# Weights laid out by contraction rows on the host, and the block that turned them removed

## The edit

The host hands over gate, up, down, the projections' weights, `wo` and the routed weights by contraction rows, `w2` turned, and gate's and up's scales and A factors side by side. The block `weights` is gone. The widening of the integers runs on VectorE between the pairs of the first block, the cutting of the two B factors on GpSimd there; down's low-rank product and its addition stand at the head of the gated block. The first block has four buffers `y` instead of two, its loops are written out, and the statistics of its first four tiles stand ahead of the product of `w1` and `w2`. The projections' weights are loaded in the gated block straight to their place.

```diff
+def load_gated_weights(sp, m, dram, GB, UB, down_scale):
+    for k in range(PARTS):
+        sp.dma_start(GB[k * RANK:(k + 1) * RANK, :], dram["gate_B"]).then_inc(m.low_in, 16)
+        sp.dma_start(UB[k * RANK:(k + 1) * RANK, :], dram["up_B"]).then_inc(m.low_in, 16)
...
 # setup_and_sparse, SyncE
+            for c in range(DC):
+                sp.dma_start(W1[:, c * D:(c + 1) * D], dram["w1"][c * P:(c + 1) * P, :]).then_inc(w_in[c], 16)
+                sp.dma_start(W2T[:, c * D:(c + 1) * D], dram["w2T"][c * P:(c + 1) * P, :]).then_inc(w_in[c], 16)
...
+            load_gated_weights(sp, m, dram, GB, UB, down_scale)
+            sp.dma_start(up_q, dram["up_qT"]).then_inc(m.up_in, 16)
+            sp.dma_start(m.i32(DOWNQ_AT, IT * D), dram["down_qT"]).then_inc(m.down_in, 16)
             sp.wait_ge(attn0_ready, DC)
+            sp.dma_start(gate_q, dram["gate_qT"]).then_inc(m.gate_in, 16)
 # GpSimd
+            def cut_factor(B, rest, at, step):
+                first, second = low_factors(m, at)
+                if step == 0:
+                    alone(pool.tensor_copy(second, B))
+                    alone(pool.tensor_copy(first[one, :], B[one, :]))
+                elif step == 1:
+                    alone(pool.tensor_tensor(out=rest, in0=B, in1=second, op=ALU.subtract))
+                elif step == 2:
+                    alone(pool.tensor_copy(first[two, :], rest[two, :]))
+                    alone(pool.tensor_copy(first[three, :], rest[three, :]))
+                elif step == 3:
+                    alone(pool.tensor_copy(second[two, :], rest[two, :]))
+                    alone(pool.tensor_tensor(out=first[three, :], in0=rest[three, :], in1=first[three, :], op=ALU.subtract))
+            for u in range(TILES // 2):
                 for p in range(2):
                     pool.wait_ge(stats_ready, u * 2 + p + 1)
                     branch_rstd(pool, m, pool_seq, p).then_inc(branch_rstd_ready, 1)
+                if u == 2:
+                    pool.wait_ge(m.low_in, 16 * LOW_LOADS)
+                if 2 <= u < 6:
+                    pool.wait_ge(branch_rstd_ready, u * 2 + 2)
+                    cut_factor(GB, gate_rest, GATE_LOW_AT, u - 2)
+                    cut_factor(UB, up_rest, UP_LOW_AT, u - 2)
 # TensorE
-            pe.wait_ge(weights_in[0], 16)
-            pe.wait_ge(consts_ready, 2)
             for dc in range(DC):
-                for tc in range(DC):
-                    last = pe.transpose(m.banks[dc][:, tc * P:(tc + 1) * P], W2[:, tc * D + dc * P:tc * D + (dc + 1) * P], m.ident)
-                last.then_inc(w2_turned, 1)
...
+                pe.wait_ge(w_in[dc], 32)
+                for sc in range(DC):
                     last = pe.matmul(m.banks[4 + sc][:, :], W1[:, dc * D + sc * P:dc * D + (sc + 1) * P],
                                      W2T[:, dc * D:(dc + 1) * D], start=dc == 0, stop=dc == DC - 1)
...
 # VectorE
+            dve.sem_inc(added, Y)                      # Y = 4
+            def widen(W, q, ready, c):
+                if c == 0:
+                    dve.wait_ge(ready, 16)
+                dve.tensor_scalar(out=W[:, c * INNER:(c + 1) * INNER], in0=q[:, c * INNER:(c + 1) * INNER],
+                                  scalar1=-Q_ZERO, scalar2=None, op0=ALU.add)
+            def widen_down(i):
+                if i == 0:
+                    dve.wait_ge(m.down_in, 16)
+                at = DOWNQ_AT + i * D
+                dve.scalar_tensor_tensor(out=m.f32(at, D), in0=m.i32(at, D), scalar=-Q_ZERO, in1=down_scale,
+                                         op0=ALU.add, op1=ALU.mult)
+            x_statistics(0)
...
+            for c in range(1, 4):
+                x_statistics(c)
+            for u in range(TILES // 2):
                 for p in range(2):
                     dve.wait_ge(gelu_ready, u * 2 + (p + 3))
+                    branch_stats(dve, m, dve_seq, p, y[(u * 2 + p) % Y]).then_inc(stats_ready, 1)
+                if u == 2:
+                    dve.wait_ge(m.low_in, 16 * LOW_LOADS)
+                    dve.tensor_scalar(out=m.scales, in0=m.scales, scalar1=Q_STEP, scalar2=None, op0=ALU.mult)
+                    dve.tensor_scalar(out=down_scale, in0=down_scale, scalar1=Q_STEP, scalar2=None, op0=ALU.mult).then_inc(scaled, 1)
+                if 2 <= u < 4:
+                    for c in range(2 * (u - 2), 2 * (u - 1)):
+                        widen(WU, up_q, m.up_in, c)
+                if u == 3:
+                    dve.wait_ge(scaled, 1)
+                if 3 <= u < 7:
+                    for i in range(3 * (u - 3), min(3 * (u - 2), IT)):
+                        widen_down(i)
+                if 4 <= u:
+                    widen(WG, gate_q, m.gate_in, u - 4)
                 for p in range(2):
                     dve.wait_ge(branch_rstd_ready, u * 2 + p + 1)
+                    branch_add(dve, m, dve_seq, p, y[(u * 2 + p) % Y], u * 2 + p).then_inc(added, 1)
-def load_small_weights(sp, m, dram):
-def weights(nc, m, s, dram):
...
 # gated, TensorE
+            def down_low(i):
+                if i >= len(product_bank):             # five banks
+                    pe.wait_ge(wd_ready, i - len(product_bank) + 1)
+                r = rows(i)
+                pe.matmul(product_bank[i % len(product_bank)][0:r, :], m.f32(DAT_AT + i * P, P)[0:RANK, 0:r], m.f32(DB_AT, D)[0:RANK, :],
+                          start=True, stop=True).then_inc(product_made, 1)
+            for i in range(IT):
+                down_low(i)
             for t in range(G):
                 turn(0, t)
             low_t(0)
+            pe.wait_ge(wd_ready, IT)
             over_groups(pe, group)
 # gated, VectorE
+            for i in range(IT):
+                r = rows(i)
+                dve.wait_ge(product_made, i + 1)
+                dve.tensor_tensor(out=m.f32(WD_AT + i * D, D)[0:r, :], in0=product_bank[i % len(product_bank)][0:r, :],
+                                  in1=m.f32(WD_AT + i * D, D)[0:r, :], op=ALU.add).then_inc(wd_ready, 1)
             x_parts(0, dve_seq)
...
 # output, TensorE and ScalarE: turns and copies of wo, lora_A, Wr, lora_B
-            for c in range(n_weights):
...
-        for stage in (setup_and_sparse, weights, gated, project, attention, output, routed):
+        for stage in (setup_and_sparse, gated, project, attention, output, routed):
```

More of the change, by code:

```diff
@@ L63 @@
 SLOT = IT * D
[L64 to L69, removed]
+UPQ_AT, DOWNQ_AT, GATEQ_AT = REG, REG + SLOT, REG + 2 * SLOT
+WD_AT, HT_AT, WQKV_AT = DOWNQ_AT, UPQ_AT, GATEQ_AT
+WU_AT = GATEQ_AT + 3 * DC * D
+WG_AT = WU_AT + DC * INNER // 2
+ATTN0_AT = WG_AT + DC * INNER // 2
+GATE_LOW_AT = ATTN0_AT + DC * D
+UP_LOW_AT = GATE_LOW_AT + INNER
+BOTH_A_AT = UP_LOW_AT + INNER
+WORK = BOTH_A_AT + DC * 2 * RANK
+GATED_WORDS = 12800
+DAT_AT = WORK + GATED_WORDS
+DB_AT = DAT_AT + INNER
 V_AT = REG
@@ L131, in __init__ @@
         self.shift = self.f32(c, TILES); c += TILES
-        self.scales = self.f32(c, 2 * IT + DC); c += 2 * IT + DC
+        self.scales = self.f32(c, 2 * IT); c += 2 * IT
         self.zero16 = self.f32(c, TILES); c += TILES
@@ L222, with low_factors @@
 BRANCH_ADD_STEPS = 5
+def low_factors(m, at):
+    return m.bf16(at, INNER)[0:TRIPLE, :], m.bf16(at + INNER // 2, INNER)[0:TRIPLE, :]
+TRIPLE = 3 * RANK
+LOW_LOADS = 11
+def load_gated_weights(sp, m, dram, GB, UB, down_scale):
+    for k in range(PARTS):
+        sp.dma_start(GB[k * RANK:(k + 1) * RANK, :], dram["gate_B"]).then_inc(m.low_in, 16)
+        sp.dma_start(UB[k * RANK:(k + 1) * RANK, :], dram["up_B"]).then_inc(m.low_in, 16)
+    sp.dma_start(m.f32(DB_AT, D)[0:RANK, :], dram["down_B"]).then_inc(m.low_in, 16)
+    sp.dma_start(m.f32(DAT_AT, INNER)[0:RANK, :], dram["down_AT"]).then_inc(m.low_in, 16)
+    sp.dma_start(m.f32(BOTH_A_AT, DC * 2 * RANK), dram["both_A"]).then_inc(m.low_in, 16)
+    sp.dma_start(m.scales, dram["scales"]).then_inc(m.low_in, 16)
+    sp.dma_start(down_scale, dram["down_scale"].unsqueeze(0).to_broadcast([P, D])).then_inc(m.low_in, 16)
@@ L225, in setup_and_sparse @@
 def setup_and_sparse(nc, m, s, dram):
-    W2, W2T = m.f32(GATEQ_AT, DC * D), m.f32(GATEQ_AT + 2048, DC * D)
-    W1, MASK = m.f32(GATEQ_AT + 4096, DC * D), m.f32(GATEQ_AT + 6144, DC * D)
+    W2T, W1, MASK = (m.f32(GATEQ_AT + k * DC * D, DC * D) for k in range(3))
     attn0 = m.f32(ATTN0_AT, DC * D)
-    B_ROWS = 65
-    b2, b2_rest = m.f32(UP_LOW_AT, D)[0:B_ROWS, :], m.f32(UP_LOW_AT + D, D)[0:B_ROWS, :]
-    b2_parts, ones = m.bf16(UP_LOW_AT + 2 * D, D)[0:B_ROWS, :], m.bf16(UP_LOW_AT + 3 * D, P)[0:B_ROWS, :]
@@ L234, in setup_and_sparse @@
[L234 to L238, removed]
+    B_ROWS, Y = 65, 4
+    take = m.taker(WORK, DAT_AT)
+    xn, xT, y = [take(D) for _ in range(2)], [take(D) for _ in range(2)], [take(D) for _ in range(Y)]
+    cst, st16 = take(6 * P), take(6 * TILES)
+    b2, b2_rest = take(D)[0:B_ROWS, :], take(D)[0:B_ROWS, :]
+    b2_parts, ones = take(D, BF16)[0:B_ROWS, :], take(P, BF16)[0:B_ROWS, :]
@@ L239, in setup_and_sparse @@
```

(201 more changed lines are left out.)

191 lines of the change are left out of this document (removed), and 5 rows, old and new, of the table _NAMES.

## The program it belongs to

```python
def _qlinear(x, q, scale, A, Bm):                  # gate, up: 512 -> 1376; down: 1376 -> 512
    w = (q.astype(jnp.float32) - 7.5) * (scale * 0.005)[:, None]
    return jnp.einsum('bsh,oh->bso', x, w) + 0.02 * (x @ A @ Bm)       # rank 32

attn = jnp.einsum('ds,td->st', w1, w2) * sparse_mask
x = x + ln(gelu(ln(x) @ attn + b2))                                    # first block
g, u = _qlinear(ln(x), gate...), _qlinear(ln(x), up...)
x = x + ln(_qlinear(silu(g) * u, down...))                             # gated block
x = x + ln(sparse_attention(ln(x) @ wq.T, ... wk.T, ... wv.T) @ wo.T)
low = jnp.einsum('bsd,hrd->bshr', ln(x), A)
x = x + ln(2 * jnp.einsum('bshr,hor,bsh->bso', low, B, 8 * softmax(ln(x) @ Wr.T + br)))
```

## Baseline

| what | value |
|---|---|
| median of three runs | 1639.01 us |
| profiled execution: its time, its span | 1637.74 us, 1635.9 us |
| busy over the span: TensorE, VectorE, ScalarE, GpSimd | 1401.3, 1087.5, 827.3, 404.0 us |
| VectorE's first statistics of a pair in the first block | at 40.33 us |
| 34.5 to 110 us (pairs of the first block): TensorE, VectorE busy; granted clock | 67.28, 54.22 us; 0.97 |
| 110 to 178 us (block `weights`): TensorE, VectorE busy; granted clock | 46.39, 46.92 us; 0.58 |
| 178 to 205 us (head of the gated block): TensorE busy; granted clock | 21.37 us; 0.70 |
| 205 to 500 us (gated block): TensorE busy; granted clock | 288.88 us; 1.00 |
| output block: first turn of a weight, end of ScalarE's last copy of one | 1453.8, 1459.4 us |

### Its profile

The page is one execution under the profiler, slowest core; times in us unless marked ns, Lnnn a source line. Parts: engine busy times, 40 slices in busy tenths (PEclk is TensorE's granted clock), DMA queues, the critical chain, the costliest instruction groups (busy, mean ns, idle before and its releaser), DMA issues. The chain is left out here.

```text
span 1635.9 us, 36841 instructions
## 1 busy us (share of the span) xinstructions
PE 1401.3 (86%) x10713; PEld 748.6 (46%) x10809; DVE 1087.5 (66%) x3636; ACT 827.3 (51%) x1562; POOL 404.0 (25%) x1251
## 2 busy tenths in 40 slices
PE   6968699999999799489989898998989899977766
PEld 3434344444444355245545454554545455443344
DVE  4786454554544359778878787887878788814556
ACT  2423441423313057357767676776767677740043
POOL 2240000000000124233433343343333344301121
PEclk9985699999999999779989999998999899998988
DMA  9400000000000025621101111110111110011111
GB/s 363 114 0 1 0 1 1 0 0 0 0 0 1 3 72 168 180 84 36 36 7 33 38 36 37 36 36 7 36 34 36 37 36 12 8 46 38 26 39 64
DMA packets 77977, 69.62 MB, mean 43 GB/s; under 512 B 44438, under 2 KB 62870, under 8 KB 77788
## 3 DMA queue, kind: packets, MB, share of 16 engines
q1 hardware_dynamic: 77788, 67.32, 13.1%
HBM read 36.90 MB, written 19.92 MB: 35 GB/s over the span
## 5 line engine op out<-in xcount | busy, mean ns | idle before, releaser
L1481 DVE TENSOR_REDUCE arena<-bank 128x32 f32<-128x512 f32 (+3 forms) x768 | 396.0, 549 | 119.6 <-PE bank L1328 58.0
L1419 ACT ACTIVATE arena<-bank 128x512 f32<-128x512 f32 x576 | 335.7, 610 | 178.3 <-PE bank L1339 103.7
L1325 PE MATMUL bank<-arena 96*128 96x512 bf16 (+3 forms) x768 | 248.8, 348 | 27.1 <-issue 19.9
L1339 PE MATMUL bank<-arena 123*128 123x512 bf16 x576 | 225.4, 396 | 10.7 <-ACT arena L1419 7.2
L1358 PE MATMUL bank<-arena 128*32 128x128 f32 x4608 | 171.7, 277 | 12.6 <-ACT arena L1419 12.4
L754 PE MATMUL bank<-arena 128*128 128x512 f16 (+1 forms) x704 | 168.2, 382 | 0.0
L199 POOL TENSOR_TENSOR arena<-arena 128x1 f32<-128x1 f32 x64 | 12.3, 192 | 586.7 <-DVE arena L195 586.2
L1577 POOL TENSOR_SCALAR arena<-arena 128x128 bf16<-128x128 bf16 x384 | 144.2, 376 | 43.3 <-DVE arena L1527 19.1
L763 PE MATMUL bank<-arena 128*128 128x512 f32 (+1 forms) x352 | 152.7, 593 | 1.6 <-DVE arena L876 1.6
L815 ACT ACTIVATE arena<-bank 128x512 f32<-128x512 f32 (+1 forms) x88 | 52.5, 597 | 174.0 <-PE bank L751 173.9
L1358 PEld LDWEIGHTS bank<-arena 128*32 128x32 f32 x4608 | 120.1, 110 | 43.0 <-ACT arena L1419 24.7
(11 more groups left out here) (217 smaller groups left out, 2298.8 us busy)
## 6 DMA issues: line engine op xcount, KB each, us to landing
arena<-qk_rows SPq DMA_DIRECT2D x16, 960.0 KB, 4.9
qk_rows<-arena SPq DMA_DIRECT2D x16, 768.0 KB, 4.1
arena<-arena SPq DMA_DIRECT2D x32, 256.0 KB, 2.8
arena<-in_x SPq DMA_DIRECT2D x4, 1024.0 KB, 12.4
out<-arena SPq DMA_DIRECT2D x16, 256.0 KB, 2.0
qk_rows<-arena SPq DMA_DIRECT2D x16, 192.0 KB, 4.7
arena<-in_down_q SPq DMA_DIRECT2D x1, 2752.0 KB, 16.6
arena<-in_up_q SPq DMA_DIRECT2D x1, 2560.0 KB, 18.7
```

Source lines behind the costliest of these rows:

```text
L1325: last = pe.matmul(bank[:, 0:k1 - k0], query_aug[st.slot][0:ROWS, h * P:(h + 1) * P], key_aug[st.p][0:ROWS, k0:k1], start=True, stop=not d ...
L1339: last = pe.matmul(bank[:, :], key_aug[st.p][0:KROWS, j * P:(j + 1) * P], query_aug[st.slot][0:KROWS, f * N:(f + 1) * N], start=True, stop ...
L1419: act.activation(probs[u % PROBS], back_bank[u % 2][:, :], ACT.Exp, scale=float(HD) ** -0.5).then_inc(probs_ready, 1)
L1481: dve.tensor_reduce(out=cm[:, h * 64 + k0 // CHUNK:h * 64 + k1 // CHUNK], in_=score_bank[bank_of_score(front, number)][:, 0:k1 - k0].rearr ...
```

## A guess before measuring

The kernel was taken as a row of blocks, each beginning when the one before ended. From 1639 us: -59 turning block, +11 first block, +3 gated head, -4 output gave 1590; 1592 was said, 8 times in 10 between 1580 and 1608.

## Timing with the edit

Run time went down by 2.7%.

The kernel after takes 1593.85 us (median of 4, 1593.21 to 1594.30) against 1637.93 us (median of 4) for the kernel before: a ratio of 0.9728, 95% interval 0.9711 to 0.9745, or 44 us less. The profiled execution took 1593.21 us with a span of 1591.4 us, 44.5 us less than before.

| stretch, by its end | before: us | after: us | change |
|---|---|---|---|
| first block, to VectorE's last instruction (111.27; 120.39) | 111.3 | 120.4 | +9.1 |
| turning block (to 170.70) | 59.4 | - | -59.4 |
| head of the gated block, to its first group's products (192.28; 153.88) | 21.6 | 33.5 | +11.9 |
| gated block and projections, to the attention's first score (699.9; 660.7) | 507.6 | 506.8 | -0.8 |
| attention, to its last turn of an output (1450.1; 1400.8) | 750.2 | 740.1 | -10.1 |

What follows compares the result with a forecast made beforehand.

Steps and rivals of the forecast that it cites:

- The block that turned and widened the weights: Between first and gated blocks: it holds the path from 111.60 to 170.70 us, and all 59.1 us go.
- the contention: First block: GpSimd cuts both factors beside VectorE's work, costing 8 us more in waits; the total also leans costly, 1590 to 1592.
- the output block's gain: Output block: it loses its turns of weights, 4 us less.
- The first block: Added VectorE work and waits beside GpSimd, against an earlier start of VectorE's loop: the block ends 11 us later.
- two terms: First block: VectorE's added work, some 12 us showing, and waits while GpSimd cuts both factors, 8 us more.
- VectorE's loop starts: First block: without TensorE's turn of w2 and with earlier first statistics, the loop starts about 9 us sooner.
- The added VectorE work: First block: widenings and scalings take about 18 us; with about 1 us of slack per pair, some 12 show.
- down's products at the head of the gated block: Eleven low-rank products take some 14 us, less 5.5 of waiting and some 5 of warming up: 3 us more.
- a wait for the normalised tiles: Head of the gated block: TensorE waited 5.5 us there (170.7 to 176.19), which the low-rank products would fill.
- warming up: Head of the gated block: some 5 us of TensorE's warming up would be taken over by the low-rank products.
- The feared case: First block: TensorE, waiting for VectorE every pair, falls to the lower clock; about 1648 us; chance of any slower kernel 0.03.

## Afterwards

### Why the prediction came out near, and which of its steps failed

**The main cause of the gain.** The block that turned and widened the weights, with all engines waiting for its end, is gone: 59.4 us of the path (111.27 to 170.70 us), forecast as 59. What remained of its work came back in part: the first block ends 9.1 us later and the head of the gated block is 11.9 us longer. That leaves 38 us of the 44; the attention, 10.1 us shorter, and the routed block, 5.1 us longer, make up most of the rest.

**The total.** 1592 us was forecast (a sum of 1590 with 2 laid on for the contention) and 1593.85 measured, but that it came out so near was luck, since misses of opposite sign met: the head of the gated block 9 us too cheap, the output block's gain 4 us too high and 5 us in the routed block unforeseen, against 10 us in the attention and 2 in the first block.

**The first block, +11 forecast, +9.1 measured: the right direction, but two terms wrongly sized in opposite directions.** VectorE's loop starts 10.7 us sooner (40.33 to 29.65), forecast 9. The added VectorE work was put at 18 us, of which 12 should show beside a slack of 1 us in a pair. With GpSimd's cutting of the low-rank factors left out the kernel took 1576.18 us, the widening takes 13.6 us and the scalings 0.6, and VectorE's loop is 73.2 us long (30.32 to 103.56); with widening and cutting moved behind the pairs the kernel took 1601.82 us and the eight pairs alone 68.8. So only some 5 us of the added work show: VectorE's own work in a pair is 7.17 us where TensorE takes 8.66, a slack of 1.5 us. The contention with GpSimd was put at 8 us; the cutting makes the loop 17.5 us longer (90.7 instead of 73.2), and that is its size. Together the two terms are some 22 us, forecast 20, and the eight pairs by themselves are at least 2 us shorter than before (70.9). The loops are written out and there are four buffers instead of two; which of these shortened VectorE's own pair was not tried.

**The step that failed: down's products at the head of the gated block, +3 forecast, +11.9 measured.** It was argued that the clock would rise under down's eleven low-rank products, so that they take 14 us, that 5.5 us of them fall into a wait for the normalised tiles, and that they take over 5 us of warming up, for which no row was named. The granted clock stayed at 0.50 through all 19.1 us of them, 1.74 us each, although TensorE had no gap there. The wait was 5.0 us, near the forecast. Of the warming up nothing was saved: behind the products the turns of the first tiles, the eight passes of the first low-rank matmul and the first eight of the first group took 3.83, 5.38 and 3.33 us, and 3.88, 5.53 and 3.17 with the products left out. Without the products and their additions the kernel took 1580.73 us, 13.1 less.

**The output block, -4 forecast, -0.3 measured.** The turns of the weights had stood in a time in which the first gathered tiles were still on their way: the first tile's turn came 1.3 us sooner after the attention's last, no more, because it waited for its DMA, and the first products then ran longer (9.10 us for 16 passes, before 7.13), at a granted clock of 0.72 over that first tile instead of 1.00.

**Not forecast: the attention, -10.1 us.** Its code is unchanged. Before, TensorE stopped twice in each of six rounds of the loop, 19.9 and 7.9 us in all; after, once, 19.1 us. Forty idle TensorE instructions ahead of the attention, put into the kernel before, removed the second stop and 8.6 us of its attention (750.2 to 741.6 us). So the place of the code is enough for most of this gain, which then belongs to the change only by accident; that the change worked through it too is argued from the same stop being gone, and the remaining 1.5 us are not explained. The Trainium skill says in "Runtime: NRT & Kernel Launch", section "Instruction fetch mechanics", that a taken branch to code that is no longer held stops the engine until a DMA has fetched it; the stop of 3.3 us in each round of the loop (19.9 us over 6) fits this, though no row shows the fetch itself. That the second stop is a fetch as well is an inference: what was shown is that it goes when the code is moved.

**Not forecast: the routed block, +5.1 us.** Its stretch took 77.7 us in the kernel after and in each of the three kernels made from it, 72.6 in the kernel before and 73.8 in the kernel before with the forty idle instructions. The granted clock there was 0.85 instead of 0.87, and its 32 passes of the second product had a median of 686 ns instead of 597. Why the clock falls more often in it is open.

**The feared case** was TensorE falling to the lower clock in every pair of the first block, 1648 us. It did so in two pairs only: behind stops of 2.31 and 3.12 us the granted clock was 0.54 (76.2 to 79.8 us) and 0.56 (89.3 to 93.0), and the first tile's eight passes took 5.2 and 5.3 us instead of 3.60.

### What to carry to other kernels

When a block is dissolved into the gaps of another, price its pieces beside the engine that will run next to them, and count as free only the time in which the engine that takes them would have waited (VectorE's 1.5 us in a pair of 8.66): here 14 us of VectorE work and 28 us of GpSimd work in the same pairs cost 22 us, of which 17 were VectorE waiting for GpSimd. Do not count on a higher TensorE clock for a stretch merely because it is dense; look for the granted clock of the same instructions in the trace. A gain of half a per cent in a loop whose code did not change may be the place of the code: move it by some idle instructions before explaining it otherwise.

### What the runs showed of the hardware

- A wait on GpSimd strikes small instructions too: one of 128x1 elements took 2.74 us beside a GpSimd subtraction and 0.15 us without one. The statistics kept their times (671 and 694 ns with and without the cuts), and so did the two-input multiply-add on 512 columns (744 ns); there GpSimd was the one held up, 1.80 us instead of 1.32 for a cast begun 0.13 us after it.
- Eleven fp32 products with 32 rows of weights ran 19.1 us without a gap at 1.2 GHz, and the clock did not rise under them.
- Forty TensorE instructions ahead of a loop, which do nothing, made the kernel before 10.7 us faster, 8.6 of them in that loop.
